# FFN weights turned by a second load, and another order of banks and products over the last key tiles of an attention

## The diff under test

The turned layouts of the three FFN weights come as further inputs. GpSimd loads each weight in its natural layout for the scales of its rows as before, writes the reciprocal scales to a DRAM scratch, loads the turned weight over the first, reads the scales back as a row on all partitions, and multiplies, rounds and clips in the turned layout. w_gate is now rounded after output 0, w_up after output 13, w_down before output 14. The transposes "w" on TensorE and their copies fall away; VectorE copies the rounded weights to their place at visit (3, 6), in three copies. In the last block, from the visit after (2, 7) on, 18 visits in all, a visit takes its four score products first and then one product with the values over all 512 queries; the score tiles of these visits (16 tiles) turn through the banks 0, 1, 2, 6 and 7. The extra work has banks 4 and 5, except "p", which keeps four.

```diff
-MXR, EXR, SCR = 2, 4, 3
+MXR, EXR, SCR = 2, 2, 3
...
-    for k in range(8 + 6):
-        plan.setdefault((3, 4 + 8 * k // 14), []).append(("w", k))
-    plan[3, 11].append(("d", 0))
+    plan[3, 11] = [("d", 0)]
...
+LATE = GH * (KT * (NB * NG - 2) + SOON + 1 + LAG)
+RING = [0, 1, 2, 6, 7]
+
+
+def score_bank(i):
+
+    return i % SCR if i < LATE else RING[(i - LATE) % len(RING)]
+
+
+def tile_before(i):
+
+    return max([k for k in range(max(i - 8, 0), i) if score_bank(k) == score_bank(i)], default=None)
...
+        w_t = w_f.rearrange("p a b -> p (a b)")
+        wrows = big[:, 4 * NQ - 12 * D:4 * NQ - 12 * D + FF]
+        wd_f = big[:, 4 * NQ - 9 * D:4 * NQ - 9 * D + 2 * FF].rearrange("p (a b) -> p a b", a=2)
...
             def round_weight(w):
 
-                wv, wi, nt = w_views(w)
-                done = w * (IT + 1)
                 pool.wait_ge(wmax, w + 1)
-                for i in range(nt):
-                    pool.tensor_scalar(wv[:, i, :], wv[:, i, :], winv[:, w, i:i + 1], MAGIC, ALU.mult, ALU.add).then_inc(wq_ch, 1)
-                pool.wait_ge(wq_ch, done + nt)
-                pool.tensor_scalar(wv, wv, MAGIC + QMAX, MAGIC - QMAX - 1, ALU.min, ALU.max).then_inc(wq_ch, 1)
-                pool.wait_ge(wq_ch, done + nt + 1)
-                pool.tensor_scalar(wi, wv, -MAGIC, 1.0, ALU.add, ALU.mult).then_inc(wint_ready, 1)
+                if w < 2:
+                    pool.dma_start(w_scr[w, 0:(IT - 1) * P].rearrange("(i p) -> p i", p=P), winv[:, w, 0:IT - 1], allow_slow_non_contiguous=True).then_inc(wrow_out, 16)
+                    pool.dma_start(w_scr[w, (IT - 1) * P:FF].rearrange("(p o) -> p o", o=1), winv[0:ILAST, w, IT - 1:IT], allow_slow_non_contiguous=True).then_inc(wrow_out, 16)
+                    pool.dma_start(w_t[:, 0:2 * FF].rearrange("p (a i) -> p a i", a=2), (wgT, wuT)[w].rearrange("(a p) i -> p a i", p=P)).then_inc(wturned, 32)
+                    na, n = 2, FF
+                else:
+                    pool.dma_start(w_scr[2, 0:D].rearrange("(i p) -> p i", p=P), winv[:, 2, 0:2], allow_slow_non_contiguous=True).then_inc(wrow_out, 32)
+                    pool.dma_start(w_f[:, 0:IT - 1, :], wdT_in[0:(IT - 1) * P, :].rearrange("(i p) d -> p i d", p=P)).then_inc(wturned, 16)
+                    pool.dma_start(w_f[0:ILAST, IT - 1, :], wdT_in[(IT - 1) * P:FF, :]).then_inc(wturned, 16)
+                    na, n = IT, D
+                pool.wait_ge(wrow_out, 32 * w + 32)
+                pool.dma_start(wrows[:, 0:n], w_scr[w:w + 1, 0:n].to_broadcast([P, n])).then_inc(wrow_in, 16)
+                pool.wait_ge(wturned, 32 * w + 32)
+                pool.wait_ge(wrow_in, 16 * w + 16)
+                wv = w_t[:, 0:na * n]
+                by_part = wv.rearrange("p (a n) -> p a n", a=na)
+                for a in range(na):
+                    pool.tensor_tensor(by_part[:, a, :], by_part[:, a, :], wrows[:, 0:n], ALU.mult).then_inc(wq_ch, 1)
+                done = (0, 3, 6)[w] + na
+                pool.wait_ge(wq_ch, done)
+                pool.tensor_scalar(wv, wv, MAGIC, MAGIC + QMAX, ALU.add, ALU.min).then_inc(wq_ch, 1)
+                pool.wait_ge(wq_ch, done + 1)
+                pool.tensor_scalar(wint[:, w, :, :].rearrange("p a b -> p (a b)")[:, 0:na * n], wv, MAGIC - QMAX - 1, -MAGIC, ALU.max, ALU.add).then_inc(wint_ready, 1)
                 pool.wait_ge(wint_ready, w + 1)
...
-            round_weight(0)
-            load_weight(1)
             def output(n):
...
                 if n == NB * NG - 2:
                     round_weight(2)
                 output(n)
+                if n == 0:
+                    pool.wait_ge(evac, len(START))
+                    round_weight(0)
+                    load_weight(1)
+                    load_weight(2)
                 if n == NB * NG - 3:
                     round_weight(1)
-                    load_weight(2)
...
-                if i >= SCR:
-                    pe.wait_ge(exp_done, i - SCR + 1)
-                pe.matmul(PS[0:r, i % SCR, :], KR[r0:r0 + HALF, PAIRS * g + p, P * kt:P * kt + r], QR[r0:r0 + HALF, g, p, :],
+                if tile_before(i) is not None:
+                    pe.wait_ge(exp_done, tile_before(i) + 1)
+                elif i >= LATE:
+                    pe.wait_ge(mx_reduced, NCH * NB * NG + MXR)
+                pe.matmul(PS[0:r, score_bank(i), :], KR[r0:r0 + HALF, PAIRS * g + p, P * kt:P * kt + r], QR[r0:r0 + HALF, g, p, :],
...
+            def pv_whole(b, g, kt):
+
+                n = group(b, g)
+                r = rows(kt)
+                if kt == 0:
+                    pe.wait_ge(u_ready, n + 1)
+                pe.wait_ge(exp_done, 4 * (KT * n + kt) + 4)
+                for j in range(GH):
+                    mm = pe.matmul(PS[32 * j:32 * j + 32, SCR, :], V[0:r, kt, GH * g + j, :], probs[0:r, (KT * g + kt) % PRING, j, :],
+                                   start=(kt == 0), stop=(kt == KT - 1), skip_group_check=True)
+                mm.then_inc(probs_free, 1)
+
+            def late_step(b, g, kt, pvs):
+
+                if kt is not None:
+                    for j in range(GH):
+                        qk(b, g, kt, j)
+                pv_whole(*pvs)
...
-                elif k < 8:
-
-                    w, a, part = k // 4, (k // 2) % 2, k % 2
-                    pe.wait_ge(wint_ready, w + 1)
-                    for q in range(4 if part == 0 else 2):
-                        i = 4 * part + q
-                        r = irows(i)
-                        mm = pe.transpose(dst[:, P * q:P * q + r], wint[0:r, w, i, P * a:P * a + P], identb[0:r, 0:r])
-                else:
-                    i = k - 8
-                    r = irows(i)
-                    pe.wait_ge(wint_ready, 3)
-                    for a in range(HALVES):
-                        mm = pe.transpose(dst[0:r, P * a:P * a + P], wd_i[:, a, P * i:P * i + r], identb[:, :])
...
-                        if kt < KT:
+                        if last and (g, s) > (NG - 2, SOON):
+                            if kt < KT:
+                                late_step(b, g, kt, (b, g, s))
+                            elif g < NG - 1:
+                                late_step(b, g + 1, kt - KT, (b, g, s))
+                            else:
+                                late_step(b, g, None, (b, g, s))
+                        elif kt < KT:
                             step(b, g, kt, (b, g, s), chunks)
...
+            pe.wait_ge(w_moved, 3)
             keep_warm(WARM_X, 0)
...
+            def move_weight(w):
+
+                dve.wait_ge(wint_ready, w + 1)
+                src = wint[:, w, :, :].rearrange("p a b -> p (a b)")
+                if w < 2:
+                    dve.tensor_copy(qs[:, 2 * FF * w:2 * FF * w + 2 * FF], src[:, 0:2 * FF]).then_inc(w_moved, 1)
                 else:
-                    r = irows(k - 8)
-                    if k == 8:
-                        dve.wait_ge(scores, 4 * KT * (NB * NG - 1))
-                    dve.tensor_copy(wdT[0:r, k - 8, :], src[0:r, 0:D]).then_inc(extra_done, 1)
+                    dve.tensor_copy(qs[:, 4 * FF:4 * FF + IT * D], src).then_inc(w_moved, 1)
...
-                            if (g, s) == (3, 1):
+                            if (g, s) == (2, SOON + 1):
                                 weight_scales(2)
...
                             if (g, s) == (3, 6):
                                 inverse_roots()
+                                move_weight(0)
+                                move_weight(1)
+                                move_weight(2)
```

More of the change, by code:

```diff
@@ L119, in irows, with build @@
     return P if i < IT - 1 else ILAST
-def build(nc, x, ctxT, WqT, WkT, WvT, WoP, bq, bk, bv, bo, wg, wu, wd, g_x, g_f, clip_x, clip_d, out):
+def build(nc, x, ctxT, WqT, WkT, WvT, WoP, bq, bk, bv, bo, wg, wu, wd, wgT, wuT, wdT_in, g_x, g_f, clip_x, clip_d, out):
     with ExitStack() as ctx:
@@ L208, in build @@
         r_scr = nc.dram_tensor("r_scr", [GH, QB], F32, kind="Internal").ap()
+        w_scr = nc.dram_tensor("w_scr", [3, FF], F32, kind="Internal").ap()
         m_scr = nc.dram_tensor("m_scr", [2, GH * QB], F32, kind="Internal").ap()
@@ L241, in build @@
         wload, wmax, wq_ch, wint_ready, diag_ready = (sem("wload"), sem("wmax"), sem("wq_ch"), sem("wint_ready"), sem("diag_ready"))
+        wd_in, wturned, wrow_out, wrow_in, w_moved = (sem("wd_in"), sem("wturned"), sem("wrow_out"), sem("wrow_in"), sem("w_moved"))
         extra_mm, extra_done = (sem("extra_mm"), sem("extra_done"))
@@ L465, in _ @@
                 pool.tensor_tensor(parts[:, s, 1, 0:w], parts[:, s, 1, 0:w], parts[:, s, 0, 0:w], ALU.subtract).then_inc(parts_done, 1)
[L467 to L471, removed]
             def load_weight(w):
@@ L478, in load_weight @@
                 else:
-                    pool.dma_start(w_views(w)[0], wd.rearrange("(i p) d -> p i d", p=P)).then_inc(wload, 16)
+                    pool.dma_start(wd_f, wd.rearrange("(i p) d -> p i d", p=P)).then_inc(wd_in, 16)
```

(40 more changed lines are left out.)

## The program it belongs to

```python
q = x @ Wq.T + bq
k = context @ Wk.T + bk
v = context @ Wv.T + bv
attn = softmax(einsum('bihd,bjhd->bhij', q, k) * SCALE)
out = einsum('bhij,bjhd->bihd', attn, v)          # then @ Wo.T + bo
...
def _act_fake_quant(x, clip_factor):
    scale = sigmoid(clip_factor) * max(abs(x)) / 127
    return clip(round(x / scale), -128, 127) * scale
def _weight_fake_quant(w):
    scale = max(abs(w), axis=1, keepdims=True) / 127
    return clip(round(w / scale), -128, 127) * scale
...
xq = _act_fake_quant(x, clip_x[0])
gate = einsum('bsh,ih->bsi', xq, _weight_fake_quant(w_gate))
up = einsum('bsh,ih->bsi', xq, _weight_fake_quant(w_up))
h = _act_fake_quant(silu(gate) * up, clip_down[0])
down = einsum('bsi,hi->bsh', h, _weight_fake_quant(w_down))
...
x = x + tanh(g_xattn[0]) * attention(layernorm(x), ctx)
x = x + tanh(g_ffn[0]) * ffn(layernorm(x))
```

## Baseline

| | before |
|---|---|
| median of 3 runs | 722.25 us (721.75 to 727.75) |
| the profiled execution | 721.93 us, span 720.1 us |
| TensorE (PE) busy | 686.4 us, 95% of the span |
| VectorE (DVE) busy | 614.0 us, 85% |
| ScalarE (ACT) busy | 536.7 us, 75% |
| GpSimd (POOL) busy | 132.4 us, 18% |
| mean granted TensorE clock | 0.976 of full speed |

### Profiler output for the unedited kernel

The page is one execution under the profiler, slowest core; times in us unless marked ns, Lnnn a source line. Parts: engine busy times, 40 slices in busy tenths (PEclk is TensorE's granted clock), DMA queues, the critical chain, the costliest instruction groups (busy, mean ns, idle before and its releaser), DMA issues.

```text
span 720.1 us, 14751 instructions
## 1 busy us (share of the span) xinstructions
PE 686.4 (95%) x5986; PEld 313.0 (43%) x5986; DVE 614.0 (85%) x789; ACT 536.7 (75%) x974; POOL 132.4 (18%) x120
## 2 busy tenths in 40 slices
PE   5958999999999999999999999999999999999987
PEld 4823453443434343434434343434334344448474
DVE  5658677899999999998999999999989995579787
ACT  1414337888888888888888888888888886663975
POOL 9913373000000000000000000000000012200755
PEclk7979998999999999999999999999999999999998
DMA  9694359001010001000010101011000001000003
GB/s 258 168 135 154 107 136 164 25 9 28 10 33 10 26 10 31 20 17 23 27 26 10 33 11 25 10 32 23 15 16 10 5 10 50 9 2 1 0 2 117
DMA packets 27262, 32.33 MB, mean 45 GB/s; under 512 B 11997, under 2 KB 18910, under 8 KB 27194
## 3 DMA queue, kind: packets, MB, share of 16 engines
q1 hardware_dynamic: 26122, 29.02, 17.3%
q0 software_dynamic: 560, 2.16, 1.1%
q10 hardware_dynamic: 512, 0.20, 0.2%
HBM read 20.37 MB, written 10.08 MB: 42 GB/s over the span
## 4 chain that ended last, share of the span: by engine, by line
PE 85%; DVE 6%; ACT 5%; DMA 3%; issue 1%; SPq 0%; DVEq 0%; ACTq 0%
PE PS L764 33%; PE PS L752 25%; PE PS L738 14%; PE PS L704 3%; PE PS L822 2%; DVE mx L985 1%; DMA KS<-k_scr 1%; PE PS L717 1%; ACT U L593 1%; PE PS L911 1%; ACT probs L604 1%; PE PS L710 1%; ACT V L652 1%; DVE xn L942 1%; PE PS L690 1%
## 5 line engine op out<-in xcount | busy, mean ns | idle before, releaser
L604 ACT ACTIVATE probs<-PS 128x512 f32<-128x512 f32 (+1 forms) x832 | 448.2, 597 | 78.5 <-PE PS L752 65.8
L985 DVE TENSOR_REDUCE mx<-PS 128x2 f32<-128x1024 f32 x384 | 460.9, 1221 | 40.4 <-PE PS L738 37.2
L764 PE MATMUL PS<-probs,V 128*32 128x256 f32 (+1 forms) x3328 | 263.6, 392 | 0.0
L752 PE MATMUL PS<-QS,KS 64*128 64x512 f32 (+1 forms) x832 | 219.9, 493 | 6.6 <-ACT probs L604 6.2
L738 PE MATMUL PS<-KS,QS 62*128 62x512 f32 (+1 forms) x1024 | 180.0, 369 | 10.9 <-DMA KS<-k_scr 7.3
L752 PEld LDWEIGHTS PS<-QS,KS 64*128 64x128 f32 (+1 forms) x832 | 83.9, 179 | 181.7 <-ACT probs L604 160.5
L764 PEld LDWEIGHTS PS<-probs,V 128*32 128x32 f32 (+1 forms) x3328 | 67.3, 108 | 134.9 <-ACT probs L604 112.9
L738 PEld LDWEIGHTS PS<-KS,QS 62*128 62x128 f32 x1024 | 95.9, 189 | 26.9 <-DVE mx L985 9.9
L517 POOL TENSOR_TENSOR big<-U,R 128x512 f32<-128x512 f32 x15 | 19.2, 1279 | 467.7 <-DMA R<-r_scr 467.7
L717 PE MATMUL PS<-ident 128*128 128x128 f32 x316 | 38.4, 285 | 1.8 <-POOL ident L445 1.8
L717 PEld LDWEIGHTS PS<-ident 128*128 128x128 f32 x316 | 38.0, 201 | 2.6 <-POOL ident L445 1.8
(11 more groups left out here) (151 smaller groups left out, 397.0 us busy)
## 6 DMA issues: line engine op xcount, KB each, us to landing
KS<-k_scr SPq DMA_DIRECT2D x24, 200.1 KB, 10.0
q_scr<-probs SPq DMA_DIRECT2D x16, 256.0 KB
QS<-q_scr SPq DMA_DIRECT2D x32, 128.0 KB, 2.9
k_scr<-probs SPq DMA_DIRECT2D x6, 400.0 KB
x_sb<-in_x SPq DMA_DIRECT2D x4, 512.0 KB, 10.4
QS<-q_scr SPq DMA_DIRECT2D x32, 64.0 KB, 2.3
out<-xn SPq DMA_DIRECT2D x16, 128.0 KB, 1.7
R<-r_scr SPq DMA_DIRECT2D x60, 32.0 KB, 1.8
```

What stands on the lines that cost most here:

```text
L604: act.activation(probs[0:r, (KT * g + kt) % PRING, j, :], PS[0:r, (GH * q + j) % SCR, :], ACT.Exp, scale=SCALE).then_inc(exp_done, 1)
L752: pe.matmul(PS[0:r, i % SCR, :], KR[r0:r0 + HALF, PAIRS * g + p, P * kt:P * kt + r], QR[r0:r0 + HALF, g, p, :], start=True, stop=True).the ...
L764: mm = pe.matmul(PS[32 * j:32 * j + 32, SCR, c0:c0 + QB // 2], V[0:r, kt, GH * g + j, :], probs[0:r, (KT * g + kt) % PRING, j, c0:c0 + QB ...
L985: dve.tensor_reduce(top[:, p, :, t], PS[:, bank:bank + 2, :], AX.X, ALU.max).then_inc(mx_reduced, 1)
```

## A guess before measuring

TensorE was taken to set the pace over the last 18 visits, ScalarE in five of them; 5.4 us and 2.6 us saved, 8 us at best, less about one for switches and waits, gave 715.0 us, range 711.5 to 720 us.

## Timing with the edit

New time over old: 1.0366, so slower.

The changed kernel takes 751.7 us (median of 4 runs, 747.36 to 752.82) against 725.0 us for the kernel before beside it (721.75 to 727.98): a ratio of 1.0366, 95% interval 1.0319 to 1.0412. The profiled execution took 752.44 us, its span is 750.6 us.

A forecast was written before the change was run, and what follows sets the result against it.

The forecast's parts named there:

- What was said of the late visits: Last 18 visits: eleven with an output projection 5.4 us less, five after them 2.6 us less.
- what was said of the FFN weights: GpSimd's rounding of the three weights: done near 630 us, about when VectorE wants to move them; named as the risk.
- I expect all three done near 630 us: End of attention: GpSimd has rounded w_gate, w_up and w_down by about when VectorE wants to move them.
- The strongest way to the other side: End of attention: weights 15 us later, VectorE waits before normalising, more lost than won, 728 us; no chance of its own.
- the 8% that I gave to all slower times: Whole kernel: chance 0.08 of being slower by over 1%, beside 0.48 for faster by over 1% and 0.44 within 1%.
- the best case: Late visits: 5.4 us and 2.6 us less, 8 us at best, before about one off for switches and waits.
- the four score products, put at 0.86 us: Late visit with a projection: 0.86 us beside 1.00 and 1.06 us, 2.92 us in all, instead of about 3.3.
- 2.07: Five visits from 630.68 us: ScalarE's 2.07 us sets the pace over TensorE's 1.86; some 10.5 us instead of 13.1.

## Looking back

### Why the prediction was wrong

I forecast 715.0 us; the time was 751.7 us. What was said of the late visits held, what was said of the FFN weights failed.

**The main cause** is that GpSimd finished rounding w_up and w_down, two of the three FFN weights, too late in the new form. VectorE stands in front of that rounding before it copies the row of scales ("d") that the first part of the last projections ("p") waits for. The two roundings ran from 609.4 to 669.9 us, 60.5 us. VectorE found w_up ready and waited 22.9 us for w_down. TensorE had finished the last visit at 652.8 us and stood idle until 674.4 us, a wait of 21.6 us, and its products behind that cost 2.8 us more at a lower clock. With the two roundings moved out of that stretch, "p" started with no wait at all (744.66 us; what that kernel lost instead is told below). With other operations for the same rounding the kernel took 741.95 us (one run), about 10 us less, with nothing else touched. With the new visits and the old weights it took 715.26 us, so all of the loss lies with the weights.

**The step that failed** is "I expect all three done near 630 us". I had written that no row priced the trip through DRAM and the second load, and then gave the two late roundings some 37 us, counted from the moment when the scales of w_up were ready (592.7 us in the kernel before). They took 60.5 us. Of these the writes of the scales and the loads of the row took 30.0 us (9.15 + 6.37 + 9.09 + 5.35), the products 7.5 us, about what 1.28 us per 512 columns says, and the four passes 20.7 us. These passes I had counted, without saying so, at the price of the kernel before, 1.37 us for 1,408 and 1.47 us for 1,536 columns, 5.7 us in all. But the change also paired the operations anew, (add, minimum) and (maximum, add), and those pairs took 4.95 and 5.38 us: 15 of the 23 us by which the two roundings overran are these passes. The run with three passes of 1.36 to 1.47 us in place of each two shows it: its passes took 8.5 us in place of 20.7, and the wait before "p" fell by 9 us. The other 8 us lie with the transfers and the gaps between the steps.

**The strongest way to the other side** that I named was this mechanism, GpSimd late and VectorE standing in front of it, with 15 us and 728 us. It was larger, and it carried the 8% that I gave to all slower times; a chain with two unpriced links should not have got so little.

**A second loss was not foreseen.** SyncE carries a row of maxima (4 KB) through DRAM before the products of a group can go on. In group 1, the second of sixteen, this row landed 12.26 us after its issue, where 1.4 is usual, beside the scales in pieces of 4 bytes and the 0.7 MB of the turned w_gate, and the group took 43.9 instead of 33.0 us. With w_gate rounded some 58 us earlier the group took 33.0 us and the kernel 742.04 us. With the two late roundings moved to earlier groups, small moves that land in 2.0 us as a rule took 11.3 and 13.7 us beside their transfers. I had looked at GpSimd's time, and not at what its transfers meet. With most of these scales written in larger pieces the row still took 9.84 us; whether the pieces that were left or the load held it up stays open. The Trainium skill, "DMA: Bandwidth & Descriptors", section "Issuing engines are not separate DMA queues", says that transfers of all issuing engines run on the same 16 DMA engines and interleave. The trace agrees: the row was issued by SyncE, the scales and the weight by GpSimd, and the row took 12.26 us.

**What held**: I had expected the late visits to gain by taking their four score products and one whole product with the values in a row, with five score banks and without the weight turns. They became 10.2 us faster (76.0 to 65.8 us), by more than the 8 us that I had called the best case. The term that was mis-sized is the four score products, put at 0.86 us, twice a pair; four in a row took 0.66 us, so that a visit with a projection took 2.72 and not 2.92 us. The visits without one took 1.96 us, ScalarE's four exponentials back to back, where I had 2.07.

**What is left open**: the profiled run of the changed kernel came 5.6 us later to the end of its first group than that of the kernel before, which was one of its fastest runs (721.93 us; its runs went from 721.75 to 729.69 us). The six other kernels measured here stood between 145.8 and 149.0 us at that point, and the one among them with the start of the kernel before at 145.8, where the profiled run of the kernel before stood at 143.4. Between 80 and 120 us the granted clock was 0.91 in the kernel before, 0.79 in the changed kernel, and 0.87 in the run at 145.8. So I read most of the 5.6 us as a spread of single runs that goes with the clock; no run isolates it.

### What to carry to other kernels

Before work moves to an engine that is "off the path", add up its chain, trips through DRAM and waits included, against the moment at which its result is needed, and look at what the consumer holds back while it waits: here TensorE stood idle for 21.6 us behind one copy early in VectorE's order, twice the 10.2 us that the late visits had won. Whether a later place for that copy would have helped was not tried. Price each pass by a row with the same pair of operations, not by one with the same size. Small pieces and a large load put "anywhere in the idle time" of their queue still meet the small transfers that other engines wait for; put them where none of those is under way.

### What the hardware showed that I had not expected

A tensor_scalar of GpSimd over 1,536 columns took 1.47 us with (minimum, maximum) or (add, multiply) and 5.38 us with (add, minimum) or (maximum, add), 3.7 times as much; over 1,408 columns 1.36 and 4.95 us. It was so in three places of the changed kernel, near 190, 630 and 660 us. That the mix of an arithmetic operation and a minimum or maximum is the reason is argued from these four pairs, not shown beyond them. The Trainium skill, "GPSIMD Engine Reference", section "Engine selection", calls work with one input roughly line-rate on GpSimd; the fast pairs are near 1 ns a column, but the slow ones are not, and there the measurement decides.

Writing 640 scales in pieces of 4 bytes, with 64 more behind them, took 9.15 us. With the 640 in 128 pieces of 20 bytes these landed after 1.9 us, and the 64 in pieces of 4 bytes behind them after 7.0 us. For another weight, 128 pieces of 8 bytes in place of 256 of 4 took 4.37 us instead of 9.09, and the 640 KB load behind them landed in 7.0 us instead of 12.2. The Trainium skill, "DMA: Bandwidth & Descriptors", section "Rules for kernel authors", says that a non-contiguous last dimension becomes one descriptor per element and should be made contiguous; these runs agree in that fewer and larger pieces landed sooner.

After 21.6 us without work TensorE's granted clock was 0.57 of full speed over the 6.49 us of the 16 product records of "p", so most of them ran at the lower level of 1.2 GHz, and 1.00 in the 9 us behind them. In the kernel before, straight behind the visits at the full 2.4 GHz, the same products took 3.65 us.
